# Graph attention on one core: unit order, one-unit-later exponential, and scores on two 64-row tiles

**Profiler page.** The page is one execution under the profiler, slowest core; times in us unless marked ns, Lnnn a source line. Parts: engine busy times, 40 slices in busy tenths (PEclk is TensorE's granted clock), DMA queues, the critical chain, the costliest instruction groups (busy, mean ns, idle before and its releaser), DMA issues.

```text
span 1289.2 us, 36935 instructions
## 1 busy us (share of the span) xinstructions
PE 1217.3 (94%) x12672; PEld 672.0 (52%) x12672; DVE 1074.5 (83%) x2346; ACT 1035.8 (80%) x1793; POOL 713.8 (55%) x651
## 2 busy tenths in 40 slices
PE   6799999999899998999989999899998999999987
PEld 4445555555455554555545555455554555555544
DVE  5798888988789887998879978799787997888885
ACT  3788788888788886888878888788887888887885
POOL 3667455664547644576455754557445674454543
PEclk9899999999999998999999999999999999999999
DMA  7441224313143131432315222243123322224101
GB/s 227 150 107 34 67 67 107 92 35 87 48 108 91 46 88 36 113 86 60 75 39 133 79 51 75 57 111 91 34 75 89 100 71 54 63 64 111 42 2 50
DMA packets 70338, 100.34 MB, mean 78 GB/s; under 512 B 10496, under 2 KB 36352, under 8 KB 70144
## 3 DMA queue, kind: packets, MB, share of 16 engines
q1 hardware_dynamic: 70144, 97.82, 29.0%
HBM read 22.28 MB, written 8.39 MB: 24 GB/s over the span
## 4 chain that ended last, share of the span: by engine, by line
PE 88%; DVE 6%; issue 4%; SPq 1%; DMA 1%; DVEq 0%; ACT 0%; ACTq 0%
PE block_t L397 24%; PE scores L385 21%; PE parts L413 20%; PE prep L337 10%; PE prep L344 5%; PE prep L361 5%; DVE ring L533 3%; PE prep L350 2%; DVE probs_t L547 2%; SPq L234 1%; PE prep L331 1%; DMA k<-ring 0%; PE block_t L361 0%; PE block_t L337 0%; DVE rowmin L533 0%
## 5 line engine op out<-in xcount | busy, mean ns | idle before, releaser
L690 POOL TENSOR_SCALAR ring<-ring,rowinv 128x1024 f32<-128x1024 f32 x512 | 574.6, 1124 | 541.0 <-DVE rowinv L539 528.5
L533 DVE CUSTOM_DVE_ANT_0 ring<-scores,mask 128x1024 f32<-128x1024 f32 x512 | 625.1, 1221 | 178.1 <-PE scores L385 168.3
L626 ACT ACTIVATE ring<-ring,rowmin 128x1024 f32<-128x1024 f32 x512 | 590.0, 1152 | 92.9 <-DVE rowmin L533 81.9
L385 PE MATMUL scores<-k,q 128*128 128x512 f32 x1024 | 417.4, 489 | 21.4 <-issue 18.0
L397 PEld LDWEIGHTS block_t<-ident,ring 64*128 64x128 f32 x8192 | 303.2, 140 | 232.2 <-issue 232.2
L635 ACT COPY probs_t<-block_t 128x512 f32<-128x512 f32 x512 | 300.0, 586 | 135.3 <-PE block_t L397 134.5
L397 PE MATMUL block_t<-ident,ring 64*128 64x64 f32 x8192 | 367.1, 229 | 36.0 <-DVE probs_t L547 29.3
L547 DVE COPY probs_t<-block_t 128x512 f32<-128x512 f32 x512 | 351.2, 686 | 3.9 <-PE block_t L397 3.8
L385 PEld LDWEIGHTS scores<-k,q 128*128 128x128 f32 x1024 | 169.4, 191 | 268.3 <-DVE rowmin L533 140.9
L413 PE MATMUL parts<-probs_t,v 128*32 128x512 f32 x2048 | 276.5, 613 | 0.8 <-DVE probs_t L547 0.8
L626 ACT ACTIVATION_READ_ACCUMULATOR ring<-ring,rowmin 128x1 f32 x512 | 96.2, 188 | 0.0
(11 more groups left out here) (55 smaller groups left out, 426.8 us busy)
## 6 DMA issues: line engine op xcount, KB each, us to landing
q<-split SPq DMA_DIRECT2D x248, 128.0 KB, 2.7
k<-split SPq DMA_DIRECT2D x240, 128.0 KB, 2.7
xh<-in_x_dram SPq DMA_DIRECT2D x32, 256.0 KB, 4.1
res<-in_x_dram SPq DMA_DIRECT2D x32, 256.0 KB, 3.0
out_dram<-res SPq DMA_DIRECT2D x32, 256.0 KB, 2.1
mask<-in_adj_dram SPq DMA_DIRECT2D x8, 512.0 KB, 6.8
k<-ring SPq DMA_DIRECT2D x16, 128.0 KB, 2.8
q<-ring SPq DMA_DIRECT2D x8, 128.0 KB, 2.8
```

The costliest lines, as they stand in the source:

```text
L385: mm = pe.matmul(scores[u % 2][:, n * QH:(n + 1) * QH], q4[half][:, j, qt * P:(qt + 1) * P], k4[g][:, j, n * QH:(n + 1) * QH], start=True, ...
L533: dve.tensor_tensor_reduce(ring[:, slot, :], scores[u % 2][:, :], mask[:, half * QT + qt, :], 1.0, 3.4e38, ALU.add, ALU.min, rowmin[:, slo ...
L626: act.activation(ring[:, slot, :], ring[:, slot, :], ACT.Exp, bias=rowmin[:, slot:slot + 1], scale=-1.0, accum_out=rowsum[:, slot:slot + 1 ...
L690: pool.tensor_scalar(ring[:, slot, :], ring[:, slot, :], rowinv[:, slot:slot + 1], 1.0, ALU.mult, ALU.mult).then_inc(probs_ready, 1)
```

**Timings so far.**

| what | before |
|---|---|
| time, median of 3 runs | 1294.08 us (1292.72 to 1296.72) |
| the profiled execution: its own time, its span | 1290.98 us, 1289.2 us |
| TensorE (PE) matmul busy | 1217.3 us, 94% |
| VectorE (DVE) busy | 1074.5 us, 83% |
| ScalarE (ACT) busy | 1035.8 us, 80% |
| GpSimd (POOL) busy | 713.8 us, 55% |
| chain that ended last | PE 88%, DVE 6%, issue 4% |
| mean granted clock | 0.988 of full speed |

**Computes.**

```python
h = jnp.maximum(_layernorm(x, axis=-1), 0.0)
# B, N, D = 8, 1024, 256; H = 8 heads of HD = 32
q = (h @ Wq + bq).reshape(b, n, H, HD)
k = (h @ Wk + bk).reshape(b, n, H, HD)
v = (h @ Wv + bv).reshape(b, n, H, HD)
scores = jnp.einsum('bqhd,bkhd->bhqk', q, k) / jnp.sqrt(jnp.float32(HD))
scores = scores + (1.0 - adj)[None, None, :, :] * -1000000000.0
attn = jax.nn.softmax(scores, axis=-1)
out = jnp.einsum('bhqk,bkhd->bqhd', attn, v).reshape(b, n, d)
return x + out @ Wo + bo
```

**Patch.** On TensorE each step of the loop now issues the transposes of unit s first, then the scores of unit s + 5, then the attend or projection piece. VectorE copies its transposed block before it masks the new scores. The exponential moves from unit s + 5 to unit s + 4 in step s, and the reciprocal from s + 4 to s + 3. The scores, which were two matmuls over 128 contraction rows (one for each half of the keys), become four over 64 rows: rows 0 to 63 hold k of keys 0 to 511 and rows 64 to 127 k of keys 512 to 1023, each with high and low part behind one another, and the two parts accumulate in PSUM. The number of instructions and bytes of the DMAs stays as it was.

```diff
--- before.py
+++ after.py
@@ -121,7 +121,7 @@
             return ctx.enter_context(nc.semaphore(name))
 
         mask = sb("mask", [P, TILES, N])
-        k4 = [sb(f"k4_{g}", [P, HG, N], F32R) for g in range(G)]
+        k4 = [sb(f"k4_{g}", [P, HG, 2, QH], F32R) for g in range(G)]
         q4 = [sb(f"q4_{i}", [P, HG, QH], F32R) for i in range(2)]
         split = [sb(f"split_{i}", [P, 2, QH], F32R) for i in range(2)]
         v_sb = [sb(f"v_{g}", [P, TILES, P]) for g in range(G)]
@@ -226,7 +226,8 @@
                 rows = split_for(b, what, arg)[j * HD:(j + 1) * HD, :, :].bitcast(F32)
                 for r in range(2):
                     if what == "k":
-                        dst = k4[arg[0]][r * 2 * HD:(r + 1) * 2 * HD, j, arg[1] * QH:(arg[1] + 1) * QH]
+
+                        dst = k4[arg[0]][arg[1] * QP:(arg[1] + 1) * QP, j, r, :]
                         src = rows[:, r, :].unsqueeze(1).broadcast_to([HD, 2, QH])
                     else:
                         dst = q4[arg % 2][r * 2 * HD:(r + 1) * 2 * HD, j, :]
@@ -381,9 +382,11 @@
                     pe.wait_ge(first_spread[j], 2 * len(FIRST_SPLIT) * DMA)
 
                 wait_for(pe, masked_ready, U * b + u - 1)
-                for n in range(N // QH):
-                    mm = pe.matmul(scores[u % 2][:, n * QH:(n + 1) * QH], q4[half][:, j, qt * P:(qt + 1) * P],
-                                   k4[g][:, j, n * QH:(n + 1) * QH], start=True, stop=True)
+                for part in range(2):
+                    for r in range(2):
+                        rows = slice(r * QP, (r + 1) * QP)
+                        mm = pe.matmul(scores[u % 2][:, r * QH:(r + 1) * QH], q4[half][rows, j, qt * P:(qt + 1) * P],
+                                       k4[g][rows, j, part, :], start=(part == 0), stop=(part == 1))
                 mm.then_inc(scores_ready, 1)
 
             def transposes(b, u):
@@ -441,11 +444,11 @@
 
                 before = (0, *FIRST[-1]) if first else (b - 1, "o", (0, 1))
                 for s in range(U):
+                    transposes(b, s)
                     if s + AHEAD < U:
                         score(b, s + AHEAD)
                     elif not last:
                         score(b + 1, s + AHEAD - U)
-                    transposes(b, s)
                     if s % QT in (0, 2):
 
                         if s >= QT:
@@ -568,7 +571,6 @@
                 mask_and_min(0, u)
                 if u >= 2:
                     invert_sum(0, u - 2)
-            invert_sum(0, AHEAD - 2)
 
             def batch(b, first=False, last=False):
                 for s in range(U):
@@ -576,15 +578,15 @@
                     for what, arg, n in busy:
                         if what in "vo":
                             prep_out(b + n, what, arg)
+                    take_block(b, s)
                     if s + AHEAD < U:
                         mask_and_min(b, s + AHEAD)
                     elif not last:
                         mask_and_min(b + 1, s + AHEAD - U)
-                    take_block(b, s)
-                    if s + AHEAD - 1 < U:
-                        invert_sum(b, s + AHEAD - 1)
+                    if s + AHEAD - 2 < U:
+                        invert_sum(b, s + AHEAD - 2)
                     elif not last:
-                        invert_sum(b + 1, s + AHEAD - 1 - U)
+                        invert_sum(b + 1, s + AHEAD - 2 - U)
                     for what, arg, n in busy:
                         if what in "qk":
                             prep_out(b + n, what, arg)
@@ -649,7 +651,7 @@
 
                     act.wait_ge(wq_scaled, 1)
                 prep_out(0, what, arg, first_banks[n % len(first_banks)])
-            for u in range(AHEAD):
+            for u in range(AHEAD - 1):
                 exponential(0, u)
 
             def batch(b, first=False, last=False):
@@ -663,10 +665,10 @@
                         elif not first:
                             take_parts(b - 1, HEADS - 1)
                     take_block(b, s)
-                    if s + AHEAD < U:
-                        exponential(b, s + AHEAD)
+                    if s + AHEAD - 1 < U:
+                        exponential(b, s + AHEAD - 1)
                     elif not last:
-                        exponential(b + 1, s + AHEAD - U)
+                        exponential(b + 1, s + AHEAD - 1 - U)
 
             batch(0, first=True)
             with act.Fori(1, B - 1) as b:
```

**Forecast.** The prediction took TensorE to bound the loop and subtracted 20 us for the order and 26 us for the scores from 1294 us, giving 1248 us, between 1215 and 1287 us.

**Effect.** The kernel now needs 2.5% less time.

The changed kernel takes 1258.9 us (median of 4 runs, 1256.6 to 1260.1) against 1293.4 us of the kernel before in the same comparison: the ratio is 0.9749, with a 95% interval of 0.9731 to 0.9766, or 2.5% faster. The profiled execution took 1260.05 us, its span is 1258.3 us.

A forecast was written before the change was run, and what follows sets the result against it.

The forecast's parts named there:

- The term for the scores: On TensorE, four 64-row score matmuls replacing two 128-row ones save 0.05 us of 0.66 a unit, 26 us in all.
- The term for the order: Transposes first on TensorE, copy ahead of mask on VectorE: about 20 of 29.3 us of TensorE's waits come back.
- TensorE bounds the loop: In mid-kernel TensorE's groups stand end to end, so only shortening its own work or its waits moves the end.
- The later exponential and reciprocal cost nothing: Issuing the exponential and reciprocal later in the loop adds no time, as four units of lead remain.
- The way to the other side: Two added weight loads a score don't hide, 0.04 us each, 41 us in all, ending near 1315 us; slower: 0.18.

**Why the prediction was right, and where not.**

The forecast was 1248 us, between 1215 and 1287, from two terms: 20 us of waits saved by the new order and 26 us saved by scores on 64-row tiles. The kernel took 1258.9 us against 1293.4, 2.5% less (interval 2.3 to 2.7%), so direction and range held and the gain was 34 us instead of 46 (32 by the ratio).

**The main cause.** Where neighbouring groups use TensorE in different tilings, the hand-over takes it longer, and the change makes the scores share the 64-row tiling of the transposes that now stand right in front of them: from start to start the transposes take 0.51 to 0.53 us instead of 0.64, and a unit with an attend 2.15 us instead of 2.30. With the transposes put on the full array as well, the same full transposes passed to full-array scores in 0.79 us and to 64-row scores in 0.97 us. Scores moved from the full array to 64-row tiles changed an attend unit by -0.14 us beside 64-row transposes and by +0.20 us beside full ones. The Trainium skill has a rule for it ("TensorEngine Tiling (Array Packing)", Key Properties: "Mode switching requires drain"). By that rule the array empties before it goes on in another tiling, and the runs agree in that such a hand-over takes longer, 0.97 against 0.79 us. With the new orders alone, and the scores left on the full array, the kernel took 1284.5 us (ratio 0.9954), so that the 64-row scores are worth 0.0205 of 1291, 26.5 us, of the whole. The count of units on the timeline agrees: about 181 attend units at -0.14 us, 71 with an attend and a second piece at -0.15 and 189 projection units at +0.06 make -25 us. That a change of tiling costs time is shown; what happens in the array meanwhile, no run shows.

**The term for the scores was right in size, half right in reason.** It was put at 0.05 us a unit because weight loads would hide better and a change of tiling would go. The change of tiling went; the loads did not hide better to any size that shows: scores to the next group took 0.65 us instead of 0.66, and a projection unit, which gained no neighbour of its own tiling (it lost the one between projection and scores), became 0.06 us longer. That the mean came out at the forecast's 0.05 us a unit is luck: it is made of 0.14 us saved in half the units and 0.06 us lost in most others. That the two 64-row tiles work side by side was right, as the four matmuls of 512 columns took the 0.7 us that the two had taken. The Trainium skill ("TensorEngine Tiling (Array Packing)", Key Properties) says that tiles "can execute LdWeights and Matmul in parallel", and the trace agrees with those 0.7 us.

**The term for the order missed: 20 us forecast, 5.9 us measured** with the orders alone. TensorE's waits for VectorE's copy did fall about as forecast, from 29.3 to 7.5 us in the full change, 3.7 us of which was a stop at the start that stayed under another name. With the orders alone TensorE stood still 15.6 us less than before in the profiled execution, but was busy 12.6 us longer. What the forecast left out is that the order also decides which tilings are neighbours. In the old order a projection was followed by full-array scores; in the new one a unit with both an attend and a projection puts the attend between them, and with full-array scores such a unit grew from 3.15 to 3.36 us. About 63 of them make 13 us given away. 64-row scores bring them back to 3.21 us. Units whose second piece is the sum of the parts, on the attend's own tiling, stayed at 3.16 us with the new orders, as a count of the changes asks.

**"TensorE bounds the loop" was only nearly true.** The groups of TensorE stood end to end, but the old order had a ring of waits that closed in 4.50 us for two units in the middle and 4.59 us in the last batch: transposes, piece, scores, mask, copy, and the transposes two units on; TensorE needed 4.44. The run with 64-row scores alone shows what that means: it took 1313.3 us, 1.8% more than before, because the gain lay on a step outside the ring and the loss, 1.79 us from the start of a projection to the end of the scores behind it instead of 1.60, inside it. Copying ahead of the mask breaks the ring, and only then is TensorE's shorter work worth anything: the tiles are worth -26.5 us with the new orders and +23 us without. The forecast added two terms of which one needs the other.

**"The later exponential and reciprocal cost nothing" was not borne out, and missed the point.** With them TensorE waited 11.5 us in 11 waits for rows that GpSimd had not scaled yet, 1.1 us once in each middle batch, and the kernel before had no such waits. They were all but gone from the middle batches again when both stood one unit earlier. That kernel was also slower, so how much of the 11.5 us is the shorter lead and how much the faster pace is not shown. But they are what the new order of VectorE needs. With both one unit earlier and all else as in the full change, the kernel took 1371.3 us: ScalarE waited 319.7 us for masks that now come late in the step, and TensorE 106.7 us for ScalarE's copy. And TensorE's own order was not free either: with the scores issued ahead of the transposes again, and all else as in the full change, it took 1272.0 us, as pieces of the projections then came while VectorE was still busy ahead of its split of the last q or k (TensorE waited 27.8 us for it, 1.0 in the full change).

**The way to the other side did not come.** It priced two added weight loads at 0.04 us each. In a projection unit 0.06 us for the two did show, near the 0.08 us forecast, though no run tells whether the loads are what cost it; but the change of tiling that went in the attend units was worth more than twice as much.

What stays open: a change between projection and transposes seems to cost about half of one at the scores (0.09 us against 0.17 to 0.20), and nothing here tells why. The waits for GpSimd's rows were measured but not removed from the faster kernel, so what they cost it is not known either.

**What to carry to other kernels.**

Write down the tiling of each group in TensorE's order and count the changes in every kind of step; a change cost 0.1 to 0.2 us here, at steps of 2.2 us. Before pricing a saving on TensorE, look for a ring through the other engines that closes over two steps at nearly the same time: a saving on a step where TensorE waits for that ring anyway is worth nothing, and a small loss inside it counts in full. Where an engine is told to do its work in another order, every engine that waits for the piece now coming later has to be moved by the same step, and that takes a step of lead from the engines behind it.

**What the runs showed of the hardware.**

- Two tilings next to each other cost TensorE time even where both groups are short of nothing: full transposes to full scores 0.79 us, to 64-row scores 0.97 us; scores to a projection 0.54 us on the same tiling, 0.67 us from 64-row tiles.
- Four matmuls of 64 rows and 512 columns on two row tiles took as long (0.71 us) as two of 128 rows (0.73 us).
- Sixteen transposes of 64 rows on two tiles are faster than eight on the full array: with scores of the same tiling behind them they handed over after 0.51 to 0.53 us, the full ones after 0.79 us. With 64-row scores a projection unit grew from 2.21 to 2.59 us with the full ones, though it changes tiling as often.
- From the start of a full-array projection to the end of the scores behind it took 1.60 us with full-array scores and 1.79 us with 64-row scores.
